# QKV weight preparation in a fused decoder layer: chunk maxima through a TensorE transpose, fp16 high parts on GpSimd, four staging rooms

**Profile.** One profiled execution on the slowest core, in us unless ns is written; L12 is line 12 of the kernel. 1 busy time (PEld: TensorE's weight loads), 2 busy tenths in 40 slices (PEclk: granted clock), 3 DMA queues, 4 the chain that ended last, 5 costly groups with the idle time before them and its releaser, 6 DMA issues.

```text
span 2392.0 us, 47973 instructions
## 1 busy us (share of the span) xinstructions
PE 2014.8 (84%) x15576; PEld 1367.4 (57%) x15576; DVE 1592.2 (67%) x3805; ACT 1043.6 (44%) x2949; POOL 532.9 (22%) x520
## 2 busy tenths in 40 slices
PE   1434999999999999999999998749999999995776
PEld 0223677777777777777777776525545455453332
DVE  3334656656665665666666566557888888885998
ACT  1132455555555555555555555422222222225775
POOL 1122221121222121222211121121111111112776
PEclk9766999999999999999999999859999999997999
DMA  3221223322322323232232324452222232221222
GB/s 104 74 81 57 63 84 98 95 83 85 98 83 82 97 89 91 84 98 82 85 97 84 97 85 137 130 194 90 79 85 99 79 104 80 95 85 49 88 88 97
DMA packets 153838, 218.70 MB, mean 91 GB/s; under 512 B 17952, under 2 KB 99872, under 8 KB 153632
## 3 DMA queue, kind: packets, MB, share of 16 engines
q1 hardware_dynamic: 153632, 216.08, 27.9%
HBM read 146.81 MB, written 69.21 MB: 90 GB/s over the span
## 4 chain that ended last, share of the span: by engine, by line
issue 39%; DVE 23%; PE 19%; POOL 8%; ACT 4%; DMA 4%; SPq 1%; DVEq 1%; POOLq 0%; ACTq 0%
PE acc L694 7%; POOL probs L380 6%; PE acc L676 4%; DMA qk_bounce<-qk_parts 3%; DVE ln_newton L78 3%; PE oproj L1020 2%; DVE ln_newton L77 2%; DVE ln_newton L76 2%; ACT row L922 2%; PE probsT_ps L713 1%; DVE x L943 1%; DVE out_sb L1285 1%; PE trans L1029 1%; DVE out_sb L1281 1%; DVE col_squares L1008 1%
## 5 line engine op out<-in xcount | busy, mean ns | idle before, releaser
L694 PE MATMUL acc<-xnT,qkv_w 128*128 128x256 f16 x6144 | 721.5, 277 | 39.0 <-DVE qkv_w L500 23.8
L694 PEld LDWEIGHTS acc<-xnT,qkv_w 128*128 128x128 f16 x6144 | 608.5, 99 | 120.8 <-issue 17.8
L432 ACT ACTIVATE probs<-scores,neg_max,exp_scale 128x128 f32<-128x128 f32 x1024 | 456.0, 466 | 133.3 <-DVE neg_max L584 133.3
L380 POOL TENSOR_TENSOR probs<-probs,prob_recips 128x512 f32<-128x512 f32 x256 | 265.2, 1057 | 1082.2 <-DVE prob_recips L574 1074.7
L676 PE MATMUL acc<-qkv_w,xnT 128*128 128x512 f16 x1536 | 360.4, 385 | 41.9 <-DVE qkv_w L500 38.5
L1020 PE MATMUL oproj<-wo,ctxT_in 128*128 128x512 f16 x1536 | 358.6, 381 | 18.0 <-DMA ctxT_in<-attn_ctx 9.4
L423 ACT ACTIVATE qk<-acc,qk_bias_scaled,w_scales 128x256 f32<-128x256 f32 x256 | 147.9, 579 | 306.7 <-PE acc L694 268.5
L676 PEld LDWEIGHTS acc<-qkv_w,xnT 128*128 128x128 f16 x1536 | 148.9, 99 | 209.3 <-issue 60.5
L1020 PEld LDWEIGHTS oproj<-wo,ctxT_in 128*128 128x128 f16 x1536 | 148.6, 98 | 197.4 <-issue 30.0
L582 DVE TENSOR_REDUCE score_max<-scores 128x4 f32<-128x512 f32 x256 | 172.6, 674 | 68.8 <-PE scores L727 68.7
L432 ACT ACTIVATION_READ_ACCUMULATOR probs<-scores,neg_max,exp_scale 128x1 f32 x1024 | 217.5, 212 | 0.0
(11 more groups left out here) (135 smaller groups left out, 2412.9 us busy)
## 6 DMA issues: line engine op xcount, KB each, us to landing
qk_bounce<-qk_parts SPq DMA_DIRECT2D x512, 64.0 KB
x_group<-in_x SPq DMA_DIRECT2D x16, 1024.0 KB, 5.4
q_stack<-qk_bounce SPq DMA_DIRECT2D x128, 128.0 KB, 2.4
k_stack<-qk_bounce SPq DMA_DIRECT2D x128, 128.0 KB, 2.4
attn_ctx<-ctxT SPq DMA_DIRECT2D x32, 512.0 KB, 3.2
ctxT_in<-attn_ctx SPq DMA_DIRECT2D x32, 512.0 KB, 5.2
x_in<-in_x SPq DMA_DIRECT2D x32, 512.0 KB, 5.9
c<-in_ctx SPq DMA_DIRECT2D x32, 512.0 KB, 3.3
```

Source lines behind the costliest of these rows:

```text
L380: nc.gpsimd.tensor_tensor(probs[:, j % 2, b, :, :], probs[:, j % 2, b, :, :], rsum[:, j % 2, b, :].rearrange("p (h a) -> p h a", a=1).to_b ...
L432: ins = nc.scalar.activation(probs[:, j % 2, b, h, :], sc_ps[b][:, h, :], ACT.Exp, bias=negm[:, j % 2, b, h:h + 1], scale=escale[:, 0, j / ...
L694: ins = t.matmul(acc_of(s, n)[:, 0:GT], w[:, wp, kt, col:col + P], xT[par][:, xp, kt, :], start=(kt == 0 and xp == wp), stop=(kt == KT - 1 ...
```

**Starting point.**

| | before |
|---|---|
| median of 3 runs | 2397.72 us (2392.05 to 2408.72) |
| span of the profiled execution | 2392.0 us (its own run is the one of 2392.05) |
| TensorE busy, whole span | 2014.8 us (84%) |
| VectorE, ScalarE, GpSimd busy | 67%, 44%, 22% |
| TensorE busy in the stretches 0 to 60, 60 to 120, 120 to 180, 180 to 240 us | 6.72, 27.63, 21.07, 28.32 us |
| granted TensorE clock in these four | 1.00, 0.72, 0.64, 0.70 |
| TensorE busy in 240 to 300 and 300 to 360 us | 54.98, 59.62 us (clock 0.93, 1.00) |

**Reference program.**

```python
# x, ctx: (32, 128, 1024) fp32; attn_qkvw (1024, 3072), attn_ow (1024, 1024), ffn weight (1024, 1024)
qkv = layernorm(x) @ attn_qkvw + attn_qkvb            # 32 heads of 32
probs = softmax(q @ k^T * 32 ** -0.5)
x = x + (probs @ v) @ attn_ow + attn_ob
x = x + cross_attention(ctx, ctx, layernorm(x))       # softmax over 128 tokens
x = x + int8_linear(layernorm(x))                     # weight and rows rounded to int8 steps
```

**Modification.** The maximum over partitions no longer uses `partition_all_reduce`. VectorE spreads a chunk's column of per-partition maxima over 128 columns, TensorE transposes this square into a PSUM bank, and VectorE takes the maximum of each row of the bank. The maxima of the bias go a similar way, with two transposes. GpSimd now writes the high part (before: ScalarE), and rounds to a power of two in one instruction instead of three. The maxima of the next slot's chunk are taken at the end of a slot. There are four staging rooms: two old ones, and `v1` and `probs`, which nothing else uses yet; so four chunks are loaded at once at the start. Waits for the scales move to the instructions that read them.

```diff
+    room_of = [0, 1, 2, 3, 0, 1, 2, 0, 1, 2, 0, 1]
+    rooms = [stage[:, 0, :, :], stage[:, 1, :, :],
+             vv[1][:, :, :].rearrange("p b (k n) -> p (b k) n", n=CW),
+             probs[:, :, :, :, :].rearrange("p a b (h c) s -> p (a b h) (c s)", c=2)]
...
+    def turn_bank(n):
+        return (xT_ps[:, 0:P] if n >= 8 else pT_ps[n % 2][:, 0, :])
...
 # gpsimd
         def pow2(out, in_):
-            step(g.tensor_scalar(out, in_, TINY, None, ALU.max))
-            step(g.tensor_scalar(out, out.bitcast(I32), ROUND_BITS, None, ALU.add))
-            step(g.tensor_scalar(out.bitcast(I32), out, -ROUND_BITS, None, ALU.add))
-
-        def chunk(n):
+            step(g.tensor_scalar(out.bitcast(I32), in_.bitcast(I32), ROUND_BITS, -ROUND_BITS, ALU.add, ALU.add))
+
+        def chunk_hi(n):
+            c = order[n]
+            po.wait_ge(w_allmax, n + 1)
+            pow2(wsc[:, 1, c:c + 1], wmax[:, 1, c:c + 1])
+            step(g.tensor_scalar(wsc[:, 0, c:c + 1].bitcast(I32), wsc[:, 1, c:c + 1].bitcast(I32), -1.0, TOP_OVER,
+                                 ALU.mult, ALU.add))
+            g.tensor_scalar(w[:, HI, :, c * CW:(c + 1) * CW], staged(n), wsc[:, 0, c:c + 1], None, ALU.mult
+                            ).then_inc(w_hi, 1)
+
+        def chunk_scales(n):
...
-            po.wait_ge(w_absmax, n + 1)
-            g.partition_all_reduce(wmax[:, 1, c:c + 1], wmax[:, 0, c:c + 1], P, ABSMAX).then_inc(w_allmax, 1)
...
-                g.partition_all_reduce(bmax[:, 1, :], bmax[:, 0, :], P, ABSMAX).then_inc(b_allmax, 1)
...
         def slot(g, s, first=False, tail=False):
             if first:
-                for n in late.get(s, ()):
-                    chunk(n)
+                for n in chunks_at.get(s, ()):
+                    chunk_hi(n)
+                for n in chunks_at.get(s, ()):
+                    chunk_scales(n)
...
 # scalar
-        def chunk(n):
-            c = order[n]
-            ac.wait_ge(w_scaled, n + 1)
-            nc.scalar.activation(w[:, HI, :, c * CW:(c + 1) * CW], stage[:, n % 2, :, :], ACT.Copy,
-                                 scale=wsc[:, 0, c:c + 1]).then_inc(w_hi, 1)
...
 # vector
         def chunk_max(n):
             c = order[n]
+            ve.wait_ge(*landed(n))
+            v.tensor_reduce(wmax[:, 0, c:c + 1], staged(n), AX.XY, ALU.max, apply_absolute_value=True
+                            ).then_inc(w_absmax, 1)
+            ve.wait_ge(w_absmax, n + 1)
+            if n >= 2:
+                ve.wait_ge(w_turned, n - 1)
+            v.tensor_scalar(spread[:, n % 2, :], wmax[:, 0, c:c + 1].to_broadcast([P, P]), TINY, None, ALU.max
+                            ).then_inc(w_spread, 1)
+
+        def chunk_allmax(n):
+            c = order[n]
+            ve.wait_ge(w_turned, n + 1)
+            v.tensor_reduce(wmax[:, 1, c:c + 1], turn_bank(n), AX.X, ALU.max).then_inc(w_allmax, 1)
...
 # vector, slot: allmax at its start; low part, then the next chunk's maximum, at its end
-                for n in late.get(s, ()):
-                    chunk(n)
+                for n in chunks_at.get(s, ()) if s else ():
+                    chunk_lo(n)
+                for n in chunks_at.get(s + 1, ()):
+                    chunk_max(n)
...
 # tensor
+        def turn_max(n):
+            pe.wait_ge(w_spread, n + 1)
+            if n >= 8:
+                pe.wait_ge(xT_lo, n + 1)
+                pe.wait_ge(xT_hi, n + 1)
+            elif n >= 2:
+                pe.wait_ge(w_allmax, n - 1)
+            t.transpose(turn_bank(n), spread[:, n % 2, :], ident[:, :]).then_inc(w_turned, 1)
...
+            if first:
+                for n in chunks_at.get(s, ()) if s else ():
+                    turn_max(n)
```

More of the change, by code:

```diff
@@ L109, in phase1 @@
     bmax = sb("bias_max", [P, 2, NC_QKV], F32)
+    brow = sb("bias_max_row", [NC_QKV, 1 + P], F32)
+    spread = sb("w_max_spread", [P, 2, P], F32)
     wmax = sb("w_max", [P, 2, NC_QKV], F32)
@@ L126, in phase1 @@
     xT_ps = pb("xT_ps", [P, GT], F32)
-    w_in = [sem("w_in0"), sem("w_in1")]
+    w_in = [sem(f"w_in{i}") for i in range(4)]
     bias_in = sem("bias_in")
@@ L131, in phase1 @@
     w_absmax = sem("w_absmax")
+    w_spread = sem("w_max_spread_done")
+    w_turned = sem("w_max_transposed")
     w_allmax = sem("w_allmax")
-    b_absmax = sem("b_absmax")
-    b_allmax = sem("b_allmax")
-    w_scaled = sem("w_scaled")
+    b_steps = sem("bias_max_steps")
+    b_turned = sem("bias_max_transposed")
     w_hi = sem("w_hi")
@@ L182, in phase1, with staged, landed, before_in_room @@
     at = {c: n for n, c in enumerate(order)}
-    early = 2
-    late = {0: (2, 3), **{s: (s + 3,) for s in range(1, NC_QKV - 3)}}
+    scales_of_v = max(at[c] for c in range(V_CHUNK, NC_QKV)) + 1
+    room_of = [0, 1, 2, 3, 0, 1, 2, 0, 1, 2, 0, 1]
+    rooms = [stage[:, 0, :, :], stage[:, 1, :, :],
+             vv[1][:, :, :].rearrange("p b (k n) -> p (b k) n", n=CW),
+             probs[:, :, :, :, :].rearrange("p a b (h c) s -> p (a b h) (c s)", c=2)]
+    def staged(n):
+        return rooms[room_of[n]]
+    def landed(n):
+        return w_in[room_of[n]], 16 * (room_of[:n].count(room_of[n]) + 1)
+    def before_in_room(n):
+        same = [m for m in range(n) if room_of[m] == room_of[n]]
+        return same[-1] if same else None
+    def turn_bank(n):
+        return (xT_ps[:, 0:P] if n >= 8 else pT_ps[n % 2][:, 0, :])
+    chunks_at = {0: (2, 3), **{s: (s + 3,) for s in range(1, NC_QKV - 3)}}
     fw = [xg[:, i, :] for i in range(2)]
@@ L218, in sp_chunk @@
         c = order[n]
[L219 to L223, removed]
+        if before_in_room(n) is not None:
+            sp.wait_ge(w_lo, before_in_room(n) + 1)
+            sp.wait_ge(w_hi, before_in_room(n) + 1)
+        sp.dma_start(staged(n), w_d[:, c * CW:(c + 1) * CW].rearrange("(k p) n -> p k n", p=P)
+                     ).then_inc(landed(n)[0], 16)
     def sp_x(sp, g):
@@ L232, in sp_slot @@
             sp_x(sp, g + 1)
[L233 to L238, removed]
+        if first and 6 <= s + 5 < NC_QKV:
+            sp_chunk(sp, s + 5)
         if s == CTX_LAG - 1 and not first:
@@ L297, in sync @@
         sp_x(sp, 0)
-        for n in range(early):
+        for n in range(4):
             sp_chunk(sp, n)
@@ L303, in sync @@
                      ).then_inc(bias_in, 16)
+        for n in (4, 5):
+            sp_chunk(sp, n)
         def group(g, par, first=False, last=False):
@@ L339, in col @@
                 return wsc[:, i, c:c + 1]
-            po.wait_ge(w_absmax, n + 1)
-            g.partition_all_reduce(wmax[:, 1, c:c + 1], wmax[:, 0, c:c + 1], P, ABSMAX).then_inc(w_allmax, 1)
[L342 to L345, removed]
             step(g.tensor_scalar(col(2), col(1), 1.0 / (TOP * XN_SCALE), None, ALU.mult))
-            if n == 0:
-                po.wait_ge(b_absmax, 1)
-                g.partition_all_reduce(bmax[:, 1, :], bmax[:, 0, :], P, ABSMAX).then_inc(b_allmax, 1)
-                po.wait_ge(b_allmax, 1)
             step(g.tensor_scalar(col(3), wmax[:, 1, c:c + 1], float(H), bmax[:, 1, c:c + 1], ALU.mult, ALU.add))
+            step(g.tensor_scalar(col(3), col(3), TINY, None, ALU.max))
             pow2(col(3), col(3))
@@ L362, in chunk @@
                                          ALU.mult, ALU.mult))
-            if n == at[NC_QKV - 1]:
+            if n == scales_of_v - 1:
                 bound = [wsc[:, 3, m:m + 1] for m in range(V_CHUNK, NC_QKV)]
@@ L386, in slot @@
                 nc.gpsimd.partition_all_reduce(omax[:, 4:8], omax[:, 0:4], P, ABSMAX).then_inc(wo_allmax, 1)
-        for n in range(early):
-            chunk(n)
+        for n in range(2):
+            chunk_hi(n)
+        po.wait_ge(b_steps, 4)
+        for n in range(2):
+            chunk_scales(n)
         for s in range(SLOTS):
@@ L422, in evac @@
             c = jj // 2
+            if isinstance(gq, int) and gq == 0:
+                ac.wait_ge(scales_done, at[c] + 1)
             nc.scalar.activation(qk32[:, n, :], bank[:, 0:GT], ACT.Identity,
@@ L429, in exps @@
             ac.wait_ge(negm_ready, unit + 1)
+            if isinstance(unit, int) and unit == 0:
+                ac.wait_ge(w_lo, room_of.index(3) + 1)
             wait(ac, pT_ready, unit - 4 + 1)
@@ L445, in slot @@
                 ac.wait_ge(pv_ready, 8 * gq + j + 1)
+                if isinstance(gq, int) and gq == 0:
+                    ac.wait_ge(scales_done, scales_of_v)
                 if j == 0:
@@ L459, in slot @@
                 evac(quad(0), 0)
-            if first:
-                for n in late.get(s, ()):
-                    chunk(n)
             if quad(SCORES_LAG):
@@ L491, in chunk_max, with chunk_lo, bias_max @@
             c = order[n]
-            ve.wait_ge(w_in[n % 2], 16 * (n // 2 + 1))
-            v.tensor_reduce(wmax[:, 0, c:c + 1], stage[:, n % 2, :, :], AX.XY, ALU.max, apply_absolute_value=True).then_inc(w_absmax, 1)
-        def chunk(n):
+            ve.wait_ge(*landed(n))
[7 more added lines that the diff above has]
```

(62 more changed lines are left out.)

**After the run.** Faster: a run takes 2.6% less time than it did.

The changed kernel took 2334.82 us (median of 4 runs, 2329.69 to 2338.96) against 2398.18 us before (median of 4, 2392.05 to 2408.72): a ratio of 0.974, with a 95% interval of 0.971 to 0.9771. The forecast was 2310 us with a range of 2275 to 2350. The profiled execution, with a span of 2336.8 us, is the slowest of the four, and that of before is the fastest of its kernel, so the two spans lie only 55.2 us apart.

The account below looks back on a forecast made before the run. GpSimd's chain per weight chunk, 17.2 us apart, was taken as the bound, not TensorE. First product near 29 us, slot 0 ending near 48 and eight slots of 13.5 us put slot 9 88 us earlier: 2310 us, range 2275 to 2350.

Parts of the forecast that it names:

- Where the saving lands: From 300 us on TensorE is busy nearly all the time, so whatever group 0 finishes earlier reaches the end undiminished.
- The first product: TensorE's start: chunk maxima at about 17 us, two high parts by 27, first product near 29, 28 us earlier.
- the cost of the high part on GpSimd: GpSimd's write of 2,048 columns per chunk: 4.2 us, as four 512-column instructions, within some 10 us busy a chunk.
- Slot 0: The first slot, with its two chunks, was to end near 48 us.
- Slots 1 to 8: At 13.5 us each, they were to put slot 9 at about 156 us instead of 244.
- The pace of a slot: VectorE ends each slot with low part and next maximum, TensorE's turn waits: 13 to 14 us a slot, not 10.
- The strongest way to end slower: GpSimd's wide writes collide with VectorE's work: high part 12.6 us, chunk 18 us, time about 2425 us.
- a little: Amount to come off the 88 us gain for slower clock while TensorE is sparse; no size given.
- the full 88 us: How much earlier slot 9 was to start, at about 156 us instead of 244.

**Why the prediction was right in its direction and too high in its gain.**

**What made the kernel faster.** The weight chunks of the start used to follow each other at the pace of GpSimd's all-reduce over partitions: some 6 us ahead of it, 0.4 us of work and 7 us behind it in which GpSimd did nothing that the profile counts, and 3.8 us of scale steps, together the 17.2 us between two chunks. The transpose takes the place of the first three, some 14 us, with a spread of 0.23, a transpose of 0.48 and a row maximum of 0.29 us. That is shown: with the all-reduce alone put back into the changed kernel it took 2470.8 us instead of 2334.8, 136 us more and slower than the kernel before. These 136 us are more than the change gained: there the all-reduce and GpSimd's write of 5.47 us lie in one chain, and a chunk took 24.4 us instead of 17.2. With two staging rooms instead of four it took 2334.7 us, so the rooms had no measurable part in the gain. The shorter scale steps and the earlier maxima were not taken back one by one; their share is open.

**Where the saving lands.** The prediction held that whatever group 0 finishes earlier reaches the end undiminished, as TensorE is busy nearly all the time behind it. Nearly so: the products of slot 9 start 68.3 us earlier, and the medians are 63.4 us apart (the two profiled executions 55.2). Some 5 us are lost later by the medians, 13 in the profiled pair, of which 10 between groups 2 and 14; a longer pause at the end of the loop body, below, is a candidate and not shown to be the cause. "Busy nearly all the time" holds up to about 1,400 us only: the page after has 7, 5 and 7 tenths from 1,402 to 1,577 us and 5 to 8 tenths in the last 290 us, much as before, and most of the lead passes through these too.

**The first product.** Forecast near 29 us, 28 us earlier; it starts at 31.76, 25.4 us earlier. The first low part was held up: started at 23.60 us beside GpSimd's second high part (23.48 to 28.93), the two low parts took 8.01 us together instead of 4.7.

**The step that failed: the cost of the high part on GpSimd.** The prediction priced the write of 2,048 columns at 4.2 us, four times an instruction of 512 columns. That was another operation, a product of two tensors, and the real write takes 5.47 us, 30% more. Worse, the prediction counted it as GpSimd's own busy time only, and gave the collision with VectorE as the way to end slower, not as a certain cost. It was a certain cost: in each of slots 1 to 8 one of VectorE's copy-like steps stands still until the write ends, for 0.3 to 5.0 us beyond its usual length, 15.8 us in all (not all of it need lie on the path). Slot 0, which handles two chunks, was to end near 48 us and ended at 57.51; this is half of what was missing. Slots 1 to 8 were put at 13.5 us and took 14.8 on average (57.51 to 176.17 in eight slots). Together slot 9 came at 176 us instead of 156, and the gain was 63 us instead of 88; the time still lay inside the stated range. With the high parts back on ScalarE, where one takes 2.0 us, the kernel took 2309.6 us, 25.2 us less. That is as large as the miss (24.8 us), though the edit takes away all of the write on GpSimd and not only what was underestimated. That this time, 2309.6 us, is also the forecast of 2310 us is a coincidence, as the forecast had a write of 4.2 us on GpSimd in it. How the 25.2 us divide between GpSimd's longer chain and VectorE's standing still was not measured by a run.

This is how the standing still looks. In the trace of the changed kernel GpSimd's write of 2,048 columns starts at 87.13 and ends at 92.61 us; a layernorm step of VectorE on two columns, which takes 0.17 us elsewhere, starts at 87.49 and ends at 92.63:

```profile
87.13 5.48 POOL L359 TENSOR_SCALAR qkv_w<-v,w_scales 128x2048 f16<-128x2048 f32 x1
87.49 5.14 DVE L73 TENSOR_SCALAR ln_newton<-ln_mean_var 128x2 f32<-128x2 f32 x1
...
92.67 0.17 DVE L74 TENSOR_SCALAR ln_newton<-ln_newton 128x2 int32<-128x2 int32 x1
```

The Trainium skill, in "SBUF — State Buffer", section "SBUF: two separate sides", says that VectorE and GpSimd share a pair of ports under an exclusive lock, held by whoever starts first for the whole instruction, and that VectorE asks for it in its two-port modes or with two SBUF inputs. This trace agrees: the 5.14 us of that step end 0.02 us behind the write, and in the other direction GpSimd's one-column step at 51.95 us lasted 2.12 us (0.26 elsewhere) beside VectorE's low part, which has two SBUF inputs. A reduction over PSUM that ran beside the write, at 105.94 us, kept its 0.69 us.

**The pace of a slot.** The prediction named the right mechanism: VectorE ends each slot with low part and maximum, and TensorE's turn waits for that. The trace has TensorE waiting 78.5 us for the spread within the first 200 us (54.0 and 24.5 us). That this wait sets the slot could not be seen while the write ran on GpSimd: with the next chunk's maximum taken ahead of the low part the kernel took 2329.8 us, about the same, as VectorE then ran into the middle of the write (a 0.28 us cast lasted 5.19 us). With both edits, high parts on ScalarE and maximum first, it took 2297.3 us, 12.3 less than with the high parts on ScalarE alone, and slots came down from 13.9 us to 11.6.

**The strongest way to end slower** was a write of 12.6 us on GpSimd, from one 512-column instruction of 3.15 us. The write itself never took longer than 5.67 us. The 3.15 us were 1.04 us of work and 2.1 us of being held: in the kernel before, two of these instructions that began at 198.83 us, just behind the start of VectorE's low part (198.73, 2.35 us), took 4.16 us together instead of 2.04:

```profile
198.73 2.35 DVE L500 SCALAR_TENSOR_TENSOR qkv_w<-w_stage,w_scales,qkv_w 128x2048 f16<-128x2048 f32 x1
...
198.83 4.16 POOL L380 TENSOR_TENSOR probs<-probs,prob_recips 128x512 f32<-128x512 f32 x2 [0.18 <-POOL exp_scale L361]
```

So the excess was one wait for VectorE's instruction; it says nothing of how a write's time grows with its columns. The worst case named the collision, and was wrong in who pays most for it: VectorE, not GpSimd.

**Two other terms.** The forecast takes off "a little" for the slower clock in words, but its 2310 us is the time before less the full 88 us. And the worst case of 2425 us does not follow from its own 18 us a chunk, as the high parts of the kernel before were already 16.6 to 22.8 us apart from the second on (52.55 to 235.83 us), 18.3 on average.

**What to carry to other kernels.**

What an instruction costs a chain can be far more than its busy time: look for the idle time around an operation ("issue", some 13 us around each all-reduce), not for its busy time (0.41 us). When an elementwise write moves to GpSimd, take its price from a row of the same operation, and count beside it the time in which VectorE's copy-like and two-input instructions stand still; here ScalarE, which was mostly idle, was the better place. And if a reordering that should pay doesn't, look for an instruction that now lasts many times its usual length before the theory is given up: here two edits brought 25 and 5 us by themselves and 37.5 together.

**What the runs showed of the hardware beside this.**

- The maximum over partitions of one column costs 0.23 + 0.48 + 0.29 us of work by spread, transpose and row maximum, 1.1 us from the start of the spread (100.30) to the end of the row maximum (101.39), against some 14 us of elapsed time around one all-reduce on GpSimd. The 6 us ahead of it begin with the end of GpSimd's instruction before it and so can overlap with the making of the maximum (ready at 112.19 us, all-reduce at 113.74); the 7 us behind it can't.
- One pass of 2,048 columns, fp32 to fp16 with a scale per partition, took 5.47 us on GpSimd and 2.00 us on ScalarE.
- TensorE's granted clock was 0.74 to 0.75 in each of the first three 60 us stretches, a mix of its two levels, 1.2 and 2.4 GHz: the first 24 products of 256 columns behind a pause of 5 to 7.5 us took 3.3 to 5.3 us, and the next 24, behind them, 2.78 us. The Trainium skill, in "TensorE: Matmul & The Clock Gate", Part 1, has the gate follow how busy TensorE has been; the rows agree.
- Not expected, and not settled: in the later groups TensorE's pause at the end of the loop body grew from 1.9 us (435.36 us in the trace of before) to 2.7 us (366.74 after), and the granted clock, 1.00 behind it before, was 0.84 for the next 7 us after. Groups 2 to 14 took 83.9 us each on average before (296.6 to 1386.8 us) and 84.6 after (227.4 to 1327.3), 10 us in all in these two profiles. Between 400 and 1200 us the pauses were 1.7 to 2.1 us before and 1.9 to 2.9 us in the kernels that hold the change. Whether it comes from the longer program or from where the loop lies in memory was not tried.
